# First phase of a four-phase program: per-token running sums exchanged for masked products inside 128-token tiles

### What is the reference?

```python
x  = layernorm(x)
q, k, v = split(x @ Wqkv + bqkv)
kerq = square(gamma_q * normalise(q) + beta_q)     # normalise: mean, std (ddof=1) over all 128 channels
kerk = square(gamma_k * normalise(k) + beta_k)
kv   = cumsum(einsum('bhtf,bhtg->bhtfg', kerk, v), axis=2)          # 8x8 per head and token
out  = einsum('bhtf,bhtfg->bhtg', kerq, kv)
Z    = 1 / (einsum('bhtf,bhtf->bht', kerq, cumsum(kerk, axis=2)) + 1e-6)
x    = x0 + (out * Z) @ Wo + bo
```

### Which lines change?

The per-token outer products and running sums go. For each tile, TensorE forms the products of k features with q features per head: the 16 heads lie in four groups of 32 feature rows, and `q4` holds q with all but one head of each group set to zero. That gives 16 score blocks of 128 x 128. VectorE multiplies 12 of them by a triangle of ones, ScalarE copies the other 4 and GpSimd clears their upper part. TensorE multiplies them with v and a column of ones, and gathers the results with a selecting matrix. Earlier tiles of the sequence come in through a state: outer products summed over tokens, masked to each head, multiplied by the q features. Normalising q and k becomes one GpSimd scaling: the mean is taken out of the weights, and the scale, shift and square are one ScalarE instruction after a transpose. The biases of the projection ride in the weights. The loop is written out in full.

```diff
-            def affine(own, b, i):
-                pool.wait_ge(qk_normed, b * T + i + 1)
-                own.only(nc.gpsimd.tensor_tensor(scaled[:, i % 2], normed[:, i], gamma[:, :, :], ALU.mult))
-                nc.gpsimd.tensor_tensor(shifted[:, i], scaled[:, i % 2], beta[:, :, :], ALU.add).then_inc(qk_shifted, 1)
-            def outer_product(b, i, par, first):
...
-                nc.gpsimd.tensor_tensor(
-                    outer[:, par, i, :].rearrange("p (g h f) -> p g h f", g=G, h=H),
...
+            def scale(b, hf):
...
+                nc.gpsimd.tensor_tensor(qkn[:, i, :, :].rearrange("p i a n -> p (i a) n"),
...
+            def clear(b, i):
...
+                for a in range(0, GH, 2):
+                    last = nc.gpsimd.affine_select(out=sm[:, at % 2, NG - 1, a:a + 2, :], in_=sm[:, at % 2, NG - 1, a:a + 2, :],
...
+            def scores(b, i):
...
+                if at > 0:
+                    pe.wait_ge(dve_masked, at * (NG - 1))
+                    pe.wait_ge(scores_copied, at)
+                for g in range(NG):
+                    rows = slice(g * VW, (g + 1) * VW)
+                    last = nc.tensor.matmul(PS[:, g, :], kT[rows, b % 2, i * P:(i + 1) * P],
+                                            q4[rows, b % 2, i, :, :].rearrange("p a n -> p (a n)"), start=True, stop=True)
+            def values(b, i):
...
+                for g in range(NG):
+                    for a in range(GH):
+                        last = nc.tensor.matmul(PS[a * VW:(a + 1) * VW, AVB, g * P:(g + 1) * P], v[:, b % 3, i, g * GH + a, :],
+                                                sm[:, at % 2, g, a, :], start=True, stop=True, skip_group_check=True)
...
+                elif name == "state":
+                    taken(pe, "kerk", b)
+                    for c in range(T - 1):
+                        for i in range(c + 1):
+                            last = nc.tensor.matmul(bank[:, c * H * G:(c + 1) * H * G], kerk[:, i, :], v[:, b % 3, i, :, 0:G],
+                                                    start=(i == 0), stop=(i == c), skip_group_check=True)
+                elif name[:4] == "sums":
...
+                        if i > 0:
+                            nc.tensor.matmul(bank[:, c0:c0 + H * G], qT[:, b % 2, i * P:(i + 1) * P], state[:, i - 1, :],
+                                             start=True, stop=False, skip_group_check=True)
+                        for g in range(NG):
+                            last = nc.tensor.matmul(bank[:, c0 + g * GH * G:c0 + (g + 1) * GH * G], oT[:, i, g * P:(g + 1) * P],
+                                                    sel[:, :, :].rearrange("p a n -> p (a n)"), start=(i == 0), stop=True,
+                                                    skip_group_check=True)
...
+            def mask(b, i):
...
+                for g in range(NG - 1):
+                    nc.vector.tensor_tensor(sm[:, at % 2, g, :, :], PS[:, g, :].rearrange("p (a n) -> p a n", n=P),
+                                            tri[:, :].rearrange("p (a n) -> p a n", a=1).to_broadcast([P, GH, P]),
+                                            ALU.mult).then_inc(dve_masked, 1)
```

More of the change, by code:

```diff
@@ L79, in phase_linear_attention @@
     G = D + 1
-    OUT = G * C
-    THIRD = OUT // 3
+    GH = 4
+    NG = H // GH
+    VW = 32
+    PAIR = 256
+    AVB, SMALL, N_SMALL = 4, 5, 3
     with ExitStack() as ctx:
@@ L105, in phase_linear_attention @@
[L105 to L109, removed]
+        xn, xnT = sb("xn", [P, T, C]), sb("xnT", [P, 2, S])
+        qk, qkn = sb("qk", [P, 2, T, 2, C]), sb("qkn", [P, T, 2, C])
+        v = sb("v", [P, 3, T, H, VW])
@@ new lines, in phase_linear_attention @@
+        qstats, qmv = sb("qstats", [P, T, 2, 6]), sb("qmv", [P, T, 2, 2])
+        qvar, qstd = sb("qvar", [P, T, 2]), sb("qstd", [P, T, 2])
+        qstde, qr = sb("qstde", [P, T, 2]), sb("qr", [P, T, 2])
+        qT, kT = sb("qT", [P, 2, S]), sb("kT", [P, 2, S])
+        q4 = sb("q4", [P, 2, T, GH, P])
+        sm = sb("sm", [P, 2, NG, GH, P])
+        oT = sb("oT", [P, T, S])
+        kerk, state = sb("kerk", [P, T - 1, P]), sb("state", [P, T - 1, H * G])
+        zeps, rz = sb("zeps", [P, 2, H]), sb("rz", [P, 2, H])
@@ L116, in phase_linear_attention @@
[L116 to L122, removed]
@@ L123, in phase_linear_attention @@
-        N_LOADS = 8
-        block = ctx.enter_context(nc.Block())
[L126 to L144, removed]
+        in_small = [sem(f"in_small{k}") for k in range(N_SMALL)]
@@ new lines, in phase_linear_attention @@
+        small_taken = [sem(f"small_taken{k}") for k in range(N_SMALL)]
+        qk_var, qk_std, qk_r, qk_scaled = sem("qk_var"), sem("qk_std"), sem("qk_r"), sem("qk_scaled")
+        q4_ready = sem("q4_ready")
+        in_scores, dve_masked, scores_copied, pool_masked = (sem("in_scores"), sem("dve_masked"),
+                                                             sem("scores_copied"), sem("pool_masked"))
+        in_av, oT_ready = sem("in_av"), sem("oT_ready")
+        biased = sem("biased")
@@ new lines, in phase_linear_attention, with bank_of @@
+        N_LOADS = 9
+        STEPS = range(-4, B + 1)
+        SLOTS = ((("qkv0", 2), ("qkv1", 2), ("sums1", -1)),
+                 (("qkv2", 2), ("qkv3", 2), ("kerk", 0)),
+                 (("qT", 1), ("kT", 1), ("state", 0), ("turn", -1)),
+                 (("xnT", 3), ("out", -1), ("sums0", 0)))
+        uses = [(name, n + d) for n in STEPS for slot in SLOTS for name, d in slot if 0 <= n + d < B]
+        number = {use: u for u, use in enumerate(uses)}
+        def bank_of(name, b):
+            return PS[:, SMALL + number[name, b] % N_SMALL, :]
@@ new lines, in filled, with taken, is_filled, is_taken @@
+        def filled(eng, name, b):
+            u = number[name, b]
+            eng.wait_ge(in_small[u % N_SMALL], u // N_SMALL + 1)
+        def taken(eng, name, b):
+            u = number[name, b]
+            eng.wait_ge(small_taken[u % N_SMALL], u // N_SMALL + 1)
+        def is_filled(ins, name, b):
+            ins.then_inc(in_small[number[name, b] % N_SMALL], 1)
+        def is_taken(ins, name, b):
+            ins.then_inc(small_taken[number[name, b] % N_SMALL], 1)
+        def within(b):
+            return 0 <= b < B
@@ L146, in _ @@
+        block = ctx.enter_context(nc.Block())
         @block.sync
         def _(sp):
-            with sp.Fori(0, B) as b:
+            sp.dma_start(X[:, 0, :, :], x_in[0].rearrange("(i p) c -> p i c", p=P)).then_inc(x_loaded, 16)
+            for dst, src in ((w_in[:, :, :], Wqkv.rearrange("c (a n) -> c a n", a=3)),
+                             (w_first[:, :, :], Wqkv[0:1, :].to_broadcast([P, 3 * C]).rearrange("p (a n) -> p a n", a=3)),
+                             (bias_row[:, :], bqkv.rearrange("(a n) -> a n", a=1)),
+                             (gamma[:, 0:1], gamma_q.rearrange("(n a) -> n a", a=1)),
+                             (gamma[:, 1:2], gamma_k.rearrange("(n a) -> n a", a=1)),
+                             (beta[:, 0:1], beta_q.rearrange("(n a) -> n a", a=1)),
+                             (beta[:, 1:2], beta_k.rearrange("(n a) -> n a", a=1)),
+                             (wo[:, :], Wo), (bo_bc[:, :], bcast_rows(bo, C))):
+                sp.dma_start(dst, src).then_inc(w_loaded, 16)
+            sp.wait_ge(x_loaded, 16).then_inc(x_passed, 1)
+            with sp.Fori(1, B) as b:
@@ L168, in _ @@
[L168 to L172, removed]
+            own.ran(nc.gpsimd.memset(zero[:, :], 0.0))
+            own.ran(nc.gpsimd.memset(tri[:, :], 1.0))
+            own.ran(nc.gpsimd.memset(ident[:, :], 0.0))
+            own.ran(nc.gpsimd.memset(sel[:, :, :], 0.0))
@@ new lines, in _ @@
+            own.ran(nc.gpsimd.memset(own_head[:, :, :], 1.0))
+            own.ran(nc.gpsimd.memset(xn[:, :, 0:1], 1.0))
+            own.sync()
+            own.ran(nc.gpsimd.affine_select(out=ident[:, :], in_=ident[:, :], compare_op=ALU.not_equal, fill=1.0,
+                                            base=0, pattern=[[-1, P]], channel_multiplier=1))
+            own.ran(nc.gpsimd.affine_select(out=tri[:, :], in_=tri[:, :], compare_op=ALU.is_ge, fill=0.0, base=0,
+                                            pattern=[[1, P]], channel_multiplier=-1))
@@ new lines, in _ @@
+            own.ran(nc.gpsimd.affine_select(out=sel[:, :, :], in_=sel[:, :, :], compare_op=ALU.not_equal, fill=1.0,
+                                            base=0, pattern=[[-VW, GH], [-1, G]], channel_multiplier=1))
+            own.only(nc.gpsimd.affine_select(out=own_mask[:, :, :], in_=own_head[:, :, :], compare_op=ALU.is_ge,
+                                             fill=0.0, base=0, pattern=[[-D, H], [0, G]], channel_multiplier=1))
+            nc.gpsimd.affine_select(out=own_head[:, :, :], in_=own_mask[:, :, :], compare_op=ALU.is_ge, fill=0.0,
+                                    base=D - 1, pattern=[[D, H], [0, G]], channel_multiplier=-1).then_inc(consts_ready, 1)
@@ L174, in shift_of @@
```

(298 more changed lines are left out.)

222 lines of the change are left out of this document (39 added, 183 removed).

### What does the profiler show before the change?

How to read it: one execution, slowest core, us unless ns; L and a number is a source line. 1 busy time by engine, 2 the same in 40 slices (tenths; PEclk the granted TensorE clock), 3 DMA queues, 4 the chain that set the end, 5 groups by cost and what they waited for, 6 DMA issues and landing times. The chain is left out here.

```text
span 2515.1 us, 45359 instructions
## 1 busy us (share of the span) xinstructions
PE 2115.4 (84%) x14145; PEld 1053.8 (42%) x14145; DVE 1877.9 (75%) x3156; ACT 1462.4 (58%) x3107; POOL 1390.6 (55%) x1268
## 2 busy tenths in 40 slices
PE   5778788599999999999999999964889898999648
PEld 2444444144444444444444444432444444444233
DVE  4878878378787877887787787755888787887273
ACT  3444443266666666676666667630777676777521
POOL 6899898355555666555566555413444444444320
PEclk8889899599999999999999999985999999999968
DMA  2000000000000000000000000001112121121062
GB/s 79 1 0 0 0 0 1 14 1 1 0 0 0 0 0 0 0 0 0 0 0 0 0 0 1 1 4 54 55 57 59 48 66 49 56 59 45 14 241 85
DMA packets 67522, 62.21 MB, mean 25 GB/s; under 512 B 8576, under 2 KB 58880, under 8 KB 67360
## 3 DMA queue, kind: packets, MB, share of 16 engines
q1 hardware_dynamic: 66208, 59.42, 7.8%
q10 hardware_dynamic: 1152, 0.79, 0.1%
HBM read 42.62 MB, written 17.56 MB: 24 GB/s over the span
## 5 line engine op out<-in xcount | busy, mean ns | idle before, releaser
L678 POOL TENSOR_TENSOR b_vprod<-b_xvg,b_wv 128x2560 f32<-128x2560 f32 x62 | 277.7, 4479 | 449.3 <-DVE b_wv L933 446.8
L1607 DVE TENSOR_REDUCE c_nmax<-banks 128x2 f32<-128x1024 f32 (+3 forms) x512 | 403.6, 817 | 120.5 <-PE banks L1484 111.6
L725 ACT ACTIVATE b_probT<-banks 128x512 f32<-128x512 f32 x512 | 305.8, 598 | 321.3 <-PE banks L814 320.9
L904 DVE TENSOR_REDUCE b_nmax<-banks 128x2 f32<-128x1024 f32 x256 | 312.2, 1220 | 191.9 <-PE banks L804 186.6
L1329 POOL TENSOR_SCALAR_AFFINE_SELECT c_ex<-c_ex 128x256 f32<-128x256 f32 x512 | 201.8, 406 | 328.5 <-ACT c_ex L1397 216.9
L714 ACT ACTIVATE b_prob<-banks,b_nmax 128x512 f32<-128x512 f32 x512 | 352.1, 688 | 17.6 <-DVE b_nmax L904 16.0
L814 PEld LDWEIGHTS banks<-ident,b_prob 128*128 128x128 f32 x2048 | 228.7, 141 | 261.7 <-issue 185.1
L1397 ACT ACTIVATE c_ex<-banks 128x512 f32<-128x512 f32 x512 | 277.4, 595 | 85.0 <-PE banks L1499 81.9
L814 PE MATMUL banks<-ident,b_prob 128*128 128x128 f32 x2048 | 312.6, 280 | 7.3 <-ACT b_prob L714 1.0
L825 PE MATMUL banks<-b_probT,b_v 128*64 128x512 f32 x1024 | 275.5, 616 | 29.3 <-issue 19.8
L804 PE MATMUL banks<-b_k,b_q 64*128 64x512 f32 x1024 | 291.5, 647 | 3.5 <-ACT b_prob L714 2.8
(11 more groups left out here) (231 smaller groups left out, 3835.9 us busy)
## 6 DMA issues: line engine op xcount, KB each, us to landing
d_w<-in_L_ffn_w SPq DMA_DIRECT2D x16, 1024.0 KB, 14.2
c_stack<-c_parts SPq DMA_DIRECT2D x192, 64.0 KB, 1.9
c_k<-c_stack SPq DMA_DIRECT2D x128, 96.0 KB
c_q<-c_stack SPq DMA_DIRECT2D x64, 96.0 KB
x<-in_L_attn_x SPq DMA_DIRECT2D x16, 256.0 KB, 2.8
out<-x SPq DMA_DIRECT2D x16, 256.0 KB, 3.3
c_q<-c_shifts SPq DMA_DIRECT2D x64, 12.0 KB
c_shifts<-c_cparts SPq DMA_DIRECT2D x32, 24.0 KB
```

Source lines behind the costliest of these rows:

```text
L678: own.only(nc.gpsimd.tensor_tensor(vprod[:, :, :, :], xvg[:, i, 0:VC].rearrange("p (a e k) -> p a e k", a=1, e=E).to_broadcast([P, H, E, DH]),
L725: nc.scalar.activation(probT[:, hh, i, :], PS[:, TURN + hh, :], ACT.Copy).then_inc(turned_taken, 1)
L904: nc.vector.tensor_reduce(nmax[:, pr % 2, i, :], PS[:, 2 * (i % 2):2 * (i % 2) + 2, :], AX.X, ALU.max, negate=True).then_inc(max_ready, 1)
L1607: last = nc.vector.tensor_reduce(nmax[:, hf, t, hh:hh + 2], PS[:, buf:buf + 2, c0:c0 + (t + 1) * P], AX.X, ALU.max, negate=True)
```

### How long did it take before?

| | before |
|---|---|
| median of 3 runs | 2524.68 us |
| the profiled execution | 2516.86 us, span 2515.1 us |
| whole span, busy | PE 2115.4, DVE 1877.9, ACT 1462.4, POOL 1390.6 us |
| 250 to 300 us of the span (first phase), busy of 50 us | PE 38.61, DVE 41.88, ACT 22.18, POOL 45.48; granted clock 0.90 |
| 550 to 600 us (second phase) | PE 45.36, DVE 39.65, ACT 34.63, POOL 24.70; granted clock 1.00 |

### What did the forecast say?

The first phase's pace was to pass from GpSimd to TensorE or VectorE; TensorE's terms summed to 23.8, taken as 24.2 us a sequence against 25.3, so 16 x 1.1 = 18 us less: 2507 us, range 2455 to 2555 us.

### What happened to the run time?

The kernel now needs 3.3% less time.

The changed kernel takes 2440.39 us (2439.34 to 2442.14, 4 runs) against 2524.42 us before (4 runs): ratio 0.9671, 95% interval 0.9654 to 0.9688, or 84 us less.

What follows compares the result with a forecast made beforehand.

Steps and rivals of the forecast that it cites:

- GpSimd set the old pace, and leaves the path: First phase: GpSimd, busy 45.48 of 50 us, sets 25.3 us a sequence; the change leaves it 11 to 12 us.
- TensorE's sum, 23.8 us a sequence and 24.2 with waits: First phase, TensorE: scores 4.3, values 6.4, transposes 2.9, gathering 4.1, projections, state and output 6.1 us; 24.2 us taken.
- 16 x 1.1 = 18 us: First phase: total saving, from 24.2 us a sequence against 25.3.
- the price of 0.40 us for four: First phase, TensorE: four side-by-side products of 128 columns on 32-wide strips cost 25.7/64 = 0.40 us; values 6.4 us.
- Strips of the array side by side: First phase, TensorE: row strips run side by side as column strips do; four products of 512 columns take 1.08 us.
- VectorE, 19 to 20 us a sequence, and GpSimd, 11 to 12: First phase, work after the change: VectorE 19 to 20 us a sequence, 8.3 of it twelve masks; GpSimd 11 to 12.
- Filling and draining the same as before: First phase's pipeline: filling and draining it cost about the same as before; no size given.
- The way to the other side, 27.5 us a sequence through waits for masks and banks: First phase, TensorE: less strip overlap, or waits for masks and copies; kernel 2560 us; slower by over 0.2%: 0.33.

### Why was the prediction wrong?

The kernel was forecast at 2507 us, 18 us less than before, with a range of 2455 to 2555 us. It took 2440.4 us. The direction held, and so did the mechanism in the main: GpSimd's passes go, TensorE takes over the pace. The size did not hold: TensorE's work was priced too high.

The main cause of the measured outcome: the first phase no longer runs at the pace of GpSimd (with VectorE close behind), 25.3 us a sequence, but at that of TensorE, which now works with hardly a gap (8.8 us idle over the tiles instead of 83.1) and needs 20.4 us a sequence. Over 63 tiles this is 77.6 of the 82.7 us by which the second phase starts earlier. That TensorE sets the pace was shown by issuing the products of scores and values twice, with nothing added on the other engines: the kernel took 46.4 us more, and TensorE was busy 50.00 of 50 us.

Point by point:

- **GpSimd set the old pace, and leaves the path.** Right, but only half of the story. With the affine passes alone left out of the old form it took 29 us less; with most of its outer products left out as well, 41.7 us less, at 23.1 us a sequence and with no engine full. GpSimd then had as little to do as in the new form (128.1 and 134.5 us over the tiles), so the other half of the 84 us comes only with the new form's work on VectorE, ScalarE and TensorE. What held the old form at 23.1 us was VectorE, busy 84.5 of 100 us, together with one wait of 2.9 us a sequence for the output product. Which step on TensorE and ScalarE makes that wait was not taken apart.
- **TensorE's sum, 23.8 us a sequence and 24.2 with waits.** This is the step that failed: the sum was too large, above all by its term for the products of scores and values. By starts in the trace after, the products of scores and values cost 4.0 us instead of 6.4, the gathering products 3.4 instead of 4.1, the transposes 2.4 instead of 2.9. Scores (4.3) and projection, state and output (6.1) were as priced. Together that makes 20.3 us, and 0.6 us of waiting, in the one sequence that was read; the mean of all is 20.4. With 20.4 in place of 24.2 us a sequence, the forecast of 16 x 1.1 = 18 us becomes 16 x 4.9 = 78 us.
- **Where the price of 0.40 us for four came from.** It was the busy time of a shape of a later phase, divided by its groups of four. Such a busy time runs from the first start of a group to its last end, so it holds the whole length of the last record, and what overlaps with the next group is counted in both. Doubling the products measured the real price in a dense stream: 0.87 us for 16, 0.22 us for four. In such a stream the eight records of four products start 0.027 us apart and are 0.27 us long each. By these figures four products would be busy for 7 x 0.027 + 0.27 = 0.46 us, an estimate not far from the 0.40, although the next four can start after 0.22.
- **Strips of the array side by side.** Right, and decisive. The four score products of a tile, on four strips of rows, took 1.07 us, priced at 1.08. With the same 64 products of scores and values a sequence ordered so that four in a row use the same strip, the kernel took 2517.0 us in the one run made, 76.6 us more: nearly the whole gain hangs on the order of one loop. The Trainium skill, "TensorEngine Tiling (Array Packing)", Key Properties, says that different tiles of the array can run loads and products in parallel, and gives up to 4 times for a dimension of 32 (Theoretical Speedup). The trace agrees in kind: 2.39 us for 16 products with four in a row on a strip against 1.01 us with the strips in turn, 2.4 times.
- **VectorE, 19 to 20 us a sequence, and GpSimd, 11 to 12.** Both too much: 219.1 us busy over 63 tiles are 13.9 us for VectorE, and 134.5 us are 8.5 for GpSimd. VectorE's masks were priced rightly (0.685 us each against 0.69), its small operations too high. As neither sets the new pace, this moved nothing.
- **Filling and draining the same as before.** Nearly: outside the 63 tile intervals the way to the second phase is 5 us shorter.
- **The way to the other side, 27.5 us a sequence through waits for masks and banks.** It did not happen: only 0.6 us of the sequence that was read went to a wait for a bank, and TensorE's idle time over all tiles is 0.6 us a sequence.

### What carries over to other kernels?

When an engine is relieved, look for the second limit before the gain is counted: here half the gain was hidden behind VectorE and its wait for the output product, at 23.1 us a sequence, and the new form gains more because it takes work off VectorE too. Price a dense stream on TensorE from start to start of neighbouring runs, not from the busy time of a short group, which holds the full length of its last record; here the difference was 3.5 us a sequence. Products with 32-wide weights were cheap here only where neighbours in the program went to different strips (1.01 us for 16, against 2.39), so check the inner loop's order.

### What did the runs show of the hardware?

- Four float32 products of 128 columns on four strips cost 0.22 us together when they are added to a dense stream. Sixteen of them took 1.01 us with the strips in turn and 2.39 us with four in a row on the same strip. Gathering products of only 36 columns still cost 0.2 us each (0.81 us for four, from 260.05 to 260.86 us); each has two weight loads of 128 x 128, 0.192 us a record.
- VectorE's product of the running sums with the q features took 1800 ns on average between 200 and 400 us of the kernel before, with a shortest of 1343 ns over the run; with the affine passes and most of the outer products left out it took 1517 ns. One that began at 239.20 us, inside an outer product of GpSimd (238.53 to 240.90 us), took 2.91 us. In the other direction, GpSimd's outer product took 2371 ns on average before and 2724 ns with the affine passes left out. There one that began at 269.67 us, while VectorE's product ran (269.27 to 270.62 us), took 3.18 us. These two instructions lengthen each other, so taking work off one engine does not give its whole busy time back.
- The granted clock was 0.89 over the tiles of the kernel before and 0.99 over those of the new form, where TensorE is hardly ever idle. Before, TensorE sat idle for 3.26 us until 230.78 us; from 230.6 to 233.9 us the granted clock was 0.50, the lower of its two levels, and the six records of carry products (the old form's second product, L361) that began at 230.78 us took 3.75 us together. Six others, from 241.49 us at a clock of 1.00, took 2.10. The Trainium skill, "TensorE: Matmul & The Clock Gate", What's actually happening, says that the throttled state is the default and that activity releases it; these rows agree with that. So part of the old 20 us a sequence ran at the lower level; how much of the 84 us this is was not measured.
